# A fused two-layer kernel: how the keys of the second cross attention are normalised, and where the maximum is subtracted

### Which function is being tuned?

```python
def _ln(t, w, b):                                   # EPS = 1e-6, HD = 16
    m = jnp.mean(t, axis=-1, keepdims=True)
    v = jnp.var(t, axis=-1, keepdims=True)
    return (t - m) * jax.lax.rsqrt(v + EPS) * w + b
def _attn(q, k, v):
    s = jnp.einsum('bhqd,bhkd->bhqk', q, k) * SCALE
    p = jax.nn.softmax(s, axis=-1)
    return jnp.einsum('bhqk,bhkd->bhqd', p, v)
...
kv = jnp.concatenate([y_main @ Wk + bk, y_main @ Wv + bv], axis=-1)
kv = kv.reshape(b, s2, H, 2 * HD)
k = _ln(kv[..., :HD], kn_w, kn_b)
v = kv[..., HD:]
ctx = _attn(qT, k.transpose(0, 2, 1, 3), v.transpose(0, 2, 1, 3))
...
x = x + _L1_xattn_ref(_layernorm(x, axis=-1), ctx_1024, ...)
```

### What does the change do?

In the X = 1 loop, the inverse root of the sums of squares is made by ScalarE as exp(-0.5 ln v), followed by one Newton step of three small VectorE operations, in place of GpSimd's power. VectorE multiplies the keys straight from PSUM, so that ScalarE's copy of them is gone. The norm's scale and bias with the copy out of the transpose's PSUM bank go from ScalarE to VectorE; the transposes of tile u run in slot u+1, before in slot u+2. The subtraction of the maximum goes from VectorE to GpSimd (all 896 columns). The bias is added by one matmul over 64 rows of which two count, in place of two matmuls of one row. ScalarE's function table is set explicitly before and after the loop.

```diff
...
 CT_BANKS, Y_BANKS = (0, 5), (2, 7)
-DIFF = (4 * S, W * 2)
+DIFF = (4 * S, 0)
 HV = HD + 1
...
-        b_hi, b_lo = (w[0:1, 2 * D:3 * D] for w in (w_hi, w_lo))
-        ones_r = w_hi[0:1, 3 * D:3 * D + P]
+        b_rows = w_hi[0:64, 2 * D:3 * D]
+        b_sel = w_hi[0:64, 3 * D:3 * D + P]
         keyT = sb("keyT", [P, 3, KC, CR])
...
                 wait(pe, act_v, k - 2)
+                wait(pe, dve_k1n, k - 2)
                 n_rows = rows_in(1, t)
...
                 three_passes(PS[0:n_rows, bank, :], tile_of(t, n_rows), (w_hi[:, 0:2 * D], w_lo[:, 0:2 * D]))
-                pe.matmul(PS[0:n_rows, bank, 0:D], ones_r[:, 0:n_rows], b_hi, start=False, stop=True, skip_group_check=True)
-                pe.matmul(PS[0:n_rows, bank, 0:D], ones_r[:, 0:n_rows], b_lo, start=False, stop=True, skip_group_check=True)\
+                pe.matmul(PS[0:n_rows, bank, 0:D], b_sel[:, 0:n_rows], b_rows, start=False, stop=True, skip_group_check=True)\
                     .then_inc(pe_k1.sem, 1)
...
                 wait(pe, dve_k1n, b * CT + t)
-                wait(pe, act_k1T, b * CT + t - 1)
+                wait(pe, dve_k1T, b * CT + t - 1)
                 for m in range(KC):
...
                 n_rows = rows_in(1, t)
-                wait(pe, act_k1T, b * CT + t)
+                wait(pe, dve_k1T, b * CT + t)
                 wait(pe, act_t, b * CT + t - 1)
...
                                 weighted_values(b - 1, u - PV, not odd)
-                        if stage and X == 1 and 2 <= u < CT + 2:
-                            keys_1T(b, u - 2)
+                        if stage and X == 1 and 1 <= u < CT + 1:
+                            keys_1T(b, u - 1)
                         if u == 0 and (before or sums):
...
                                ACT.Square, scale=HD ** -0.5).then_inc(act_k1s.sem, 1)
-                wait(act, pe_k1T, b * CT + t - 3)
-                act.copy(centred(t)[0:n_rows, :], PS[0:n_rows, bank, 0:D]).then_inc(act_k1c.sem, 1)
                 wait(act, pe_pv, (B + b - 2) * CT + t)
...
-            def keys_T(b, t):
+            def key_rsqrt(b, t):
                 n_rows = rows_in(1, t)
-                wait(act, pe_k1T, b * CT + t)
-                wait(act, pe_sx, B * CT + b * CT + t - 3)
-                act.activation(keyT[:, t % 3, :, 0:n_rows], PS[:, 5, 0:KC * CR].rearrange("p (m r) -> p m r", m=KC)[:, :, 0:n_rows],
-                               ACT.Identity, scale=lncol[:, 2:3], bias=lncol[:, 3:4]).then_inc(act_k1T.sem, 1)
+                wait(act, dve_k1ss, b * CT + t)
+                wait(act, dve_k1n, b * CT + t - 2)
+                act.activation(lnk[0:n_rows, t % 2, :], ssr[0:n_rows, t % 2, :], ACT.Ln).then_inc(act_k1l.sem, 1)
+                wait(act, act_k1l, b * CT + t)
+                act.activation(rkr[0:n_rows, t % 2, :], lnk[0:n_rows, t % 2, :], ACT.Exp, scale=-0.5).then_inc(act_k1r.sem, 1)
...
                 n_rows = rows_in(X, t)
+                wait(act, pool_d, K)
                 if X == 0:
-                    wait(act, pool_d, K)
-                wait(act, dve_d, K)
+                    wait(act, dve_d, K)
                 p = Sall[0:n_rows, t, :]
...
                 u = X * B + b
+                if X == 1 or not at_first(b):
+                    wait(act, pool_d, u * CT - 1)
                 if X == 0 and not at_first(b):
-                    wait(act, pool_d, u * CT - 1)
-                if X == 1 or not at_first(b):
                     wait(act, dve_d, u * CT - 1)
...
                             split_context(X, *c)
-                        if stage and X == 1 and 2 <= u < CT + 2:
-                            keys_T(b, u - 2)
                         if before and EXP + 1 - X <= u < CT + EXP:
                             probabilities(X, b - 1, u - EXP, (XD, HD)[X] ** -0.5)
+                        if stage and X == 1 and u < CT:
+                            key_rsqrt(b, u)
                         if stage and X == 1 and u >= LAG:
...
             act.wait_ge(dve_setup, 22)
-            act.copy(b_hi, bk_x1[0:1, :]).then_inc(act_whi, 1)
-            act.copy(ones_r, ones[0:1, :]).then_inc(act_whi, 1)
+            act.copy(b_rows, bk_x1[0:64, :]).then_inc(act_whi, 1)
+            act.activation(b_sel, ones[0:64, :], ACT.Copy, scale=0.0).then_inc(act_whi, 1)
+            act.wait_ge(act_whi, 4)
+            for row in (0, 32):
+                act.copy(b_sel[row:row + 1, :], ones[row:row + 1, :]).then_inc(act_whi, 1)
             for n in range(2):
...
             wait(act, dve_x, 5 * NT - 1)
+            act.preload_act_table_set("natural_log_exp_and_others")
             cross_attention(1)
+            act.preload_act_table_set("exp_and_others")
...
                 wait(dve, act_k1s, b * CT + t)
-                wait(dve, pool_k1r, b * CT + t - 2)
                 dve.tensor_reduce(ssr[0:n_rows, t % 2, :], squared[0:n_rows, :, :], AX.X, ALU.add).then_inc(dve_k1ss.sem, 1)
+            def key_newton(b, t):
+                k = b * CT + t
+                n_rows = rows_in(1, t)
+                v, y, z = ssr[0:n_rows, t % 2, :], rkr[0:n_rows, t % 2, :], vek[0:n_rows, t % 2, :]
+                wait(dve, act_k1r, k)
+                dve.tensor_tensor(z, y, y, ALU.mult).then_inc(dve_k1w.sem, 1)
+                dve.wait_ge(dve_k1w.sem, dve_k1w.done(k) - 2)
+                dve.scalar_tensor_tensor(z, z, -0.5, v, ALU.mult, ALU.mult).then_inc(dve_k1w.sem, 1)
+                dve.wait_ge(dve_k1w.sem, dve_k1w.done(k) - 1)
+                dve.scalar_tensor_tensor(y, z, 1.5, y, ALU.add, ALU.mult).then_inc(dve_k1w.sem, 1)
             def normal_keys(b, t):
+                k = b * CT + t
                 n_rows = rows_in(1, t)
-                wait(dve, pool_k1r, b * CT + t)
-                wait(dve, act_k1c, b * CT + t)
-                k = centred(t)[0:n_rows, :].rearrange("p (h d) -> p h d", h=H)
-                dve.tensor_tensor(k, k, spread(rkr[0:n_rows, t % 6, :], n_rows, HD), ALU.mult).then_inc(dve_k1n.sem, 1)
+                wait(dve, dve_k1w, k)
+                wait(dve, pe_k1, k)
+                wait(dve, pe_k1T, k - 3)
+                dve.tensor_tensor(centred(t)[0:n_rows, :].rearrange("p (h d) -> p h d", h=H),
+                                  PS[0:n_rows, t % 2, 0:D].rearrange("p (h d) -> p h d", h=H),
+                                  spread(rkr[0:n_rows, t % 2, :], n_rows, HD), ALU.mult).then_inc(dve_k1n.sem, 1)
+            def keys_T(b, t):
+                n_rows = rows_in(1, t)
+                wait(dve, pe_k1T, b * CT + t)
+                wait(dve, pe_sx, B * CT + b * CT + t - 3)
+                dve.tensor_scalar(keyT[:, t % 3, :, 0:n_rows], PS[:, 5, 0:KC * CR].rearrange("p (m r) -> p m r", m=KC)[:, :, 0:n_rows],
+                                  lncol[:, 2:3], lncol[:, 3:4], ALU.mult, ALU.add).then_inc(dve_k1T.sem, 1)
...
                             key_norms(b, u)
-                        if stage and X == 1 and 2 <= u < CT + 2:
-                            normal_keys(b, u - 2)
                         if stage and X == 1 and 1 <= u < CT:
                             key_sums(b, u)
+                        if stage and X == 1 and u > LAG:
+                            running_maximum(X, b, u - LAG - 1)
+                        if stage and X == 1 and u < CT:
+                            key_newton(b, u)
+                            normal_keys(b, u)
+                        if stage and X == 1 and 1 <= u < CT + 1:
+                            keys_T(b, u - 1)
                         for c in split_now(X, b, u, stage, ahead):
                             split_context(X, *c)
-                        if before and 0 <= u - LESS < CT:
+                        if X == 0 and before and 0 <= u - LESS < CT:
                             less_maximum(X, b - 1, u - LESS)
...
                             running_maximum(X, b, u - LAG)
-                        if stage and X == 1 and u > LAG:
-                            running_maximum(X, b, u - LAG - 1)
                         if stage and X == 1 and u == CT + LAG - 1:
...
             dve.wait_ge(act_whi, 4)
-            dve.tensor_tensor(b_lo, bk_x1[0:1, :], b_hi.bitcast(F32), ALU.subtract).then_inc(dve_wlo, 1)
+            low = b_rows[32:64]
+            dve.tensor_tensor(low, bk_x1[32:64, :], low.bitcast(F32), ALU.subtract).then_inc(dve_wlo, 1)
             dve.tensor_tensor(w_lo[:, D:2 * D], wv_x1, w_hi[:, D:2 * D].bitcast(F32), ALU.subtract)
...
-            def key_norms_1(b, t):
-                n_rows = rows_in(1, t)
-                wait(pool, dve_k1ss, b * CT + t)
-                wait(pool, dve_k1n, b * CT + t - 2)
-                pool.sem_inc(pool_beat, 1)
-                pool.tensor_tensor(rkr[0:n_rows, t % 6, :], ssr[0:n_rows, t % 2, :], nhalf[0:n_rows, 0:H], ALU.pow)\
-                    .then_inc(pool_k1r.sem, 1)
             def cross_attention(X):
...
                     for u in range(CT + LAG):
-                        if X == 1 and stage and u < CT:
```

(11 more changed lines are left out.)

### Where does the old version spend its time?

One profiled execution on the slowest core, in us unless ns is written; L12 is line 12 of the kernel. 1 busy time (PEld: TensorE's weight loads), 2 busy tenths in 40 slices (PEclk: granted clock), 3 DMA queues, 4 the chain that ended last, 5 costly groups with the idle time before them and its releaser, 6 DMA issues.

```text
span 3285.3 us, 58559 instructions
## 1 busy us (share of the span) xinstructions
PE 2797.7 (85%) x17450; PEld 1801.0 (55%) x17450; DVE 2154.8 (66%) x3176; ACT 1791.6 (55%) x4930; POOL 1829.4 (56%) x982
## 2 busy tenths in 40 slices
PE   6888799999998999999978875778888888888887
PEld 5655565555555555565545763544544445454544
DVE  4344688888888888888862443336766767676643
ACT  2233676777777777777720111127777777676511
POOL 0022577777777777777731003237767777676400
PEclk8788999999999999999987775669999999999889
DMA  3001000000000000000001000000000000000100
GB/s 120 0 0 28 10 20 20 19 17 19 19 19 13 16 19 19 19 19 19 10 28 40 0 0 2 0 22 18 16 16 14 18 14 16 16 16 4 50 0 11
DMA packets 50865, 59.81 MB, mean 18 GB/s; under 512 B 4613, under 2 KB 48073, under 8 KB 49609
## 3 DMA queue, kind: packets, MB, share of 16 engines
q1 hardware_dynamic: 50632, 57.02, 5.8%
HBM read 56.09 MB, written 0.92 MB: 17 GB/s over the span
## 4 chain that ended last, share of the span: by engine, by line
PE 56%; DVE 21%; issue 11%; ACT 8%; POOL 3%; DVEq 1%; DMA 0%; SPq 0%; ACTq 0%; POOLq 0%
PE PS L692 7%; PE PS L632 6%; PE PS L729 5%; PE PS L634 5%; PE PS L633 5%; PE PS L566 5%; PE PS L543 3%; DVE big L1614 3%; DVE big L1586 3%; DVE big L1691 3%; PE PS L745 2%; ACT scrap L1157 2%; PE PS L1044 2%; DVE big L1602 2%; PE PS L683 2%
## 5 line engine op out<-in xcount | busy, mean ns | idle before, releaser
L2083 POOL TENSOR_TENSOR rkr<-ssr,nhalf 125x16 f32<-125x16 f32 x192 | 651.6, 3406 | 229.4 <-DVE ssr L1674 227.7
L2062 POOL TENSOR_TENSOR rkr<-vek,nhalf 125x16 f32<-125x16 f32 x192 | 597.3, 3111 | 16.0
L632 PE MATMUL PS<-w_hi,c_hi 128*125 128x512 f32 x960 | 495.1, 516 | 66.3 <-ACTq L1162 25.8
L1157 ACT ACTIVATE scrap<-PS 125x128 f32<-125x128 f32 x1280 | 354.1, 277 | 147.3 <-PE PS L634 113.2
L1602 DVE TENSOR_TENSOR big<-big 125x896 f32<-125x896 f32 (+1 forms) x352 | 385.3, 1095 | 65.8 <-ACT big L1190 59.8
L1217 ACT ACTIVATE big<-big 125x896 f32<-125x896 f32 (+1 forms) x384 | 363.3, 946 | 98.1 <-POOL big L2076 83.5
L1574 DVE TENSOR_REDUCE ssr<-big 125x4 f32<-125x512 f32 x448 | 298.9, 681 | 178.3 <-ACT big L1151 174.2
L633 PE MATMUL PS<-w_lo,c_hi 128*125 128x512 f32 x960 | 383.1, 399 | 0.0
L634 PE MATMUL PS<-w_hi,c_lo 128*125 128x512 f32 x960 | 383.0, 399 | 0.0
L729 PE MATMUL PS<-big 125*128 125x448 f32 x768 | 334.5, 560 | 33.9 <-ACT big L1217 33.3
L2076 POOL TENSOR_TENSOR big<-big 125x672 f32<-125x672 f32 x192 | 345.9, 1804 | 15.5 <-ACT big L1227 15.5
(11 more groups left out here) (228 smaller groups left out, 4940.1 us busy)
## 6 DMA issues: line engine op xcount, KB each, us to landing
big<-in_ctxT_dram SPq DMA_DIRECT2D x128, 187.5 KB, 2.4
big<-in_ctx_dram SPq DMA_DIRECT2D x64, 187.5 KB
big<-in_w_dram SPq DMA_DIRECT2D x1, 2560.0 KB, 9.1
big<-in_wq_x_dram SPq DMA_DIRECT2D x1, 2048.0 KB, 8.0
big<-in_wo_x_dram SPq DMA_DIRECT2D x1, 2048.0 KB, 17.0
big<-in_factors_dram SPq DMA_DIRECT2D x1, 2048.0 KB, 7.7
big<-in_w_dram SPq DMA_DIRECT2D x1, 1280.0 KB, 11.0
big<-in_wkT_x_dram SPq DMA_DIRECT2D x1, 1024.0 KB, 10.6
```

The costliest lines, as they stand in the source:

```text
L632: pe.matmul(out, l_hi, r_hi, start=True, stop=False)
L1157: ins = act.activation(scrap[0:CR, :], PS[0:CR, n % 2, h * XD:(h + 1) * XD], ACT.Square, accum_out=ssr[0:CR, t % 2, 4 * n + h:4 * n + h + 1])
L2062: pool.tensor_tensor(rkr[0:CR, t % 6, :], vek[0:CR, t % 2, :], nhalf[0:CR, 0:H], ALU.pow)\
L2083: pool.tensor_tensor(rkr[0:n_rows, t % 6, :], ssr[0:n_rows, t % 2, :], nhalf[0:n_rows, 0:H], ALU.pow)\
```

### What were the times without the change?

| | us |
|---|---|
| median of 3 runs | 3307.27 (3292.22 to 3307.34) |
| the profiled execution | 3288.06 |
| its span in the profile | 3285.3 |

### Did it help?

The edit cost 8.2% of the run time.

| | before | after |
|---|---|---|
| median of 4 runs, us | 3303.98 (3292.22 to 3307.34) | 3574.39 (3564.03 to 3582.89) |
| the profiled execution, us | 3288.06 | 3564.03 |
| its span, us | 3285.3 | 3561.5 |
| TensorE busy, us (share) | 2797.7 (85%) | 2847.0 (80%) |
| VectorE busy, us (share) | 2154.8 (66%) | 2410.2 (68%) |

The changed kernel is slower: ratio 1.0824, 95% interval 1.0783 to 1.0865, or 270 us. The length of a sequence is the distance from one transposition of the maxima to the next in the trace, the mean of 15. 15 times 17.7 us is 265 us, so nearly all of the loss lies in that loop.

The account below looks back on a forecast made before the run. The prediction took TensorE's chain of waits, 3.5 us a slot in the second cross attention's loop, as the bound. Its sum was 3307 - 25 - 45 + 15 = 3252 us; it predicted 3253 us, range 3222 to 3300.

Parts of the forecast that it names:

- GpSimd's subtraction costs nothing but a little latency: Second cross attention: GpSimd's subtraction of 896 columns takes 2.4 us, below a slot, costing only slight latency at a sequence's start.
- One bias matmul less, 25 us: Second cross attention: one of two bias matmuls leaves TensorE's chain, 0.13 us, 192 times, so 25 us off.
- 45 of the 68.6 us of TensorE's waiting for normalised keys back: Second cross attention: the power leaves the key chain, so about 45 of 68.6 us of waits before the transposes return.
- 15 us of new waits from VectorE's fuller round: Second cross attention: VectorE gains the Newton step and transposed-key copy, loses the subtraction; 15 us of new waits added.
- The way to the other side that was named: VectorE's round comes to 3.8 us, above TensorE's slot; 0.3 us on 192 tiles gives near 3325 us; slower: chance 0.13.
- the two gains: Second cross attention: 25 us from the bias matmul removed and about 45 us from waits for normalised keys.
- ln, exp, the three small operations and the multiplication in under 2.5 us: Second cross attention: the new key chain, replacing GpSimd's power of 3.41 us a tile, should fit in under 2.5 us.
- VectorE's round in 3.3: Second cross attention: VectorE's own round for a tile was estimated at 3.3 us, close to a slot of 3.5 us.

### Why was the prediction wrong?

The forecast was 3253 us, faster than the kernel before by 50 us; the changed kernel takes 3574 us, slower by 270 us (8.2%).

**The main cause** is that GpSimd's subtraction of the maximum blocks VectorE. With the subtraction left out altogether and all the rest of the change in place the kernel took 3305.2 us, the time before (ratio 1.0002), so the 270 us hang on GpSimd's subtraction. In the changed kernel GpSimd runs the 12 subtractions of a sequence one behind the other, 2.04 us apart, for about 25 us of the 73.5 us that a sequence takes. In that time the small VectorE operations of the Newton step (three for each tile of keys, 0.17 us each elsewhere) take 2.0 us, the length of a subtraction: the second and the third always, the first in half of the tiles. As each needs the one before it, and TensorE's transposes need the last, a slot (the round of the loop that makes one tile) takes 6.1 us instead of 3.5. The stretch of these three is 221 us in the trace. With the Newton step left out and the subtractions kept the kernel took 3374.2 us, 200 us less; with a subtraction of the same size in a spare buffer, which no engine waits for, it took 3480.1 us, 175 us more than without it. The wait of exp for a slower subtraction is therefore not the main cause. How the remaining 94 us of the last figure divide between that wait and the lighter stream of the spare subtractions (1.74 us each against 2.14) is open.

Point by point:

- **"GpSimd's subtraction costs nothing but a little latency": this is the step that failed.** Its length was about right (2.1 us, forecast 2.4), and it does fit in a slot. But it was weighed as a load of GpSimd alone, with no regard to what VectorE does beside it, nor to when it runs: nothing spreads it over the slots, so it comes in a burst. What it cost in the place of nothing is 269 us. The burst is not all of it: with each subtraction held back until the Newton step of its slot was done the kernel still took 3473.0 us; the Newton operations were back at 0.17 us, but the running maximum took 1.57 us in place of 1.09 and the split of the context 1.93 in place of 0.80, and the pacing closed a round of 4.28 us that includes the subtraction. The trace of the kernel before had a sign of it. In the first cross attention, where GpSimd subtracts 672 columns beside VectorE, VectorE's subtraction of 224 columns has a shortest time of 374 ns and a longest of 1796, and its multiplication of 896 columns a shortest of 1085 and a median of 2535 ns; at the start of each of the eleven long ones a subtraction of GpSimd was running (durations in ns, least, median, longest; 700 to 2100 us).

```profile
L1691 DVE TENSOR_TENSOR big<-big x149: 374/430/1796, 699.7 to 1693.6; 125x224 f32<-125x224 f32 x149
L1656 DVE TENSOR_TENSOR big<-big x13: 1085/2535/2539, 775.1 to 1706.2; 128x896 f32 x10, 128x896 f32<-128x896 f32 x3
```

- **One bias matmul less, 25 us.** Right in an undisturbed slot of the kernel without the subtraction: 3.39 us from one slot to the next against 3.51 us, 0.12 us in 192 slots being 23 us. It shows only where TensorE sets the pace.
- **45 of the 68.6 us of TensorE's waiting for normalised keys back, against 15 us of new waits from VectorE's fuller round.** This net gain of 30 us was mis-sized apart from the subtraction. Even without it the wait before the transposes was 97.6 us, against 71.8 us before: 26 us more, about what the bias matmul gave. 60.4 of the 97.6 us were for the copy of the last transposed keys, which VectorE now makes, in an order that puts it behind a Newton step that itself waits for ScalarE's exp. With that copy put ahead of the Newton step, and still no subtraction, the kernel took 3271.9 us (ratio 0.9903), 33 us less; the wait for the copy was gone and that for the keys rose from 35.6 to 78.4 us. The granted clock in the loop was 0.92 with the first order and 0.96 with the second and in the kernel before, so part of the loss may lie there; how much is open.
- **The way to the other side that was named**, VectorE's round of 3.8 us and 3325 us, had the right engine and the wrong reason. Its own terms do not give that time either: 0.3 us on 192 tiles is 58 us, less than the 70 us of the two gains, and with the 15 us of waits the sum is 3310 us. That VectorE had nothing to spare for the subtraction beside the new key chain is shown by the subtraction put back on it: 3410.5 us, ratio 1.0321.
- **ln, exp, the three small operations and the multiplication in under 2.5 us, VectorE's round in 3.3.** Both held, as long as no subtraction runs: from the start of ln to the end of the multiplication about 1.6 us pass in the kernel without the subtraction, 0.6 of them in the three operations with their gaps, and VectorE's own operations of a slot add up to 3.2 us with these gaps.

### What carries over to other kernels?

Before work goes to an engine with time to spare, list what its neighbour runs in the same microseconds and how many inputs of each operation lie in SBUF. Here a GpSimd subtraction of 2.0 us held VectorE's operations with two such inputs, and its copy from SBUF to SBUF, until it ended, and a chain of short dependent operations paid that length at nearly every link. Look also at what starts the moved work; if only one early event releases it, it comes in a burst, however well its mean fits into a slot. An operation moved to another engine takes its place in that engine's fixed order, and a copy that others wait for should not stand behind an operation that waits itself.

### What did the runs show of the hardware that was not expected?

GpSimd's power of 16 columns does not block VectorE as its subtraction does, though it too has two inputs in SBUF and takes longer. In the kernel before it was running in most of the loop, 2.9 to 4.9 us each, and VectorE's subtraction of 896 columns, with two inputs in SBUF, took 1074 to 1111 ns in all 191 instances, 73 of which lay wholly inside a power (durations in ns, least, median, longest; 2240 to 3100 us):

```profile
L1691 DVE TENSOR_TENSOR big<-big x191: 1074/1083/1111, 2248.4 to 3099.7; 125x896 f32<-125x896 f32 x176, 109x896 f32<-109x896 f32 x15
L2083 POOL TENSOR_TENSOR rkr<-ssr,nhalf x180: 2893/3532/4892, 2243.6 to 3068.1; 125x16 f32<-125x16 f32 x165, 109x16 f32<-109x16 f32 x15
```

It is the power that waits. The 58 that began with no such operation of VectorE under way (two inputs in SBUF, or the copy of 896 columns) took 2893 to 2902 ns; the 122 that began inside one took 2995 to 4892, and with 0.24, 0.50 and 0.79 us of it still to run most often 3.00, 3.26 and 3.55 us. The Trainium skill, "SBUF — State Buffer", section "Who interferes with whom", has the lock held for the whole instruction. The subtraction bears that out (2.0 us for an operation of 0.17 us), the power does not; here the measurement decides.

The granted clock of TensorE was lower in the kernels in which it was busy for less time, though not in strict order. From 2300 to 3000 us of the span (busy us of 700, granted clock):

| kernel | busy | clock |
|---|---|---|
| before | 598.4 | 0.96 |
| the changed kernel | 484.7 | 0.84 |
| with each subtraction held back to the end of the Newton step | 531.2 | 0.88 |
| with a spare subtraction that nobody waits for | 533.4 | 0.84 |
| with the subtraction back on VectorE | 554.3 | 0.87 |
| with no Newton step | 566.1 | 0.90 |
| with no subtraction | 585.7 | 0.92 |
| with no subtraction and the copy ahead | 595.4 | 0.96 |

The two levels, 2.4 and 1.2 GHz, are seen in the four matmuls that broadcast the maxima once in a sequence. In that stretch of the kernel before they take 1.8 us together in ten of twelve sequences and 3.4 us in two; in the changed kernel 1.7 us in six of ten and 2.8 to 3.2 us in four. A single one takes 0.54 us at a granted clock of 1.00 and 0.95 us at 0.50. Ahead of the slow ones at 2758.7 us of the changed kernel TensorE had stood idle for 2.41 us, at the start of the sequence, and 1.79 us, before its first transposes; but in the kernel before an idle stretch of 2.79 us lay ahead of four that took 1.8 us. So a wait of TensorE that is followed by the lower level costs more than its own length, by up to 1.6 us in these matmuls alone; which waits bring the lower level is not shown.
